# Fronts of four stages moved into the last turns of the stages ahead of them, and routing of one group moved back into the last stage

## What was changed

Each stage becomes an object that returns, for each engine, a list of parts (the front of its first group, or of its first two) and the rest of its program. A stage whose first parts were already begun leaves them out, and the stage ahead of it runs them at set places in its last turn. The stages concerned are linear attention, the first experts, the second cross attention and rotary attention. The barriers between stages stay. The parts wait for the buffers and banks that they share with the stage ahead, and the scores of the first two groups of the second cross attention use other banks. The routing of group 6 and the normalising of group 7 leave the end of rotary attention and stand at the start of the last stage. The loops of turns are written as one plain loop with the same order of turns. In the diff lines that are only indented differently are left out.

```diff
+    def run(self, begun, following):
+        def program(of, after):
+            first, go = of
+            if not begun:
+                for part in first:
+                    part()
+            go(after[0] if following else [])
...
+        nc.clear_and_free_semaphores(self.sems)
+        nc.all_engine_barrier()
+def part_of(after, k):
+    if after:
+        after[k]()
...
+        def turn(g, s, more, ahead, after):
             scores(g, s, 0)
             scores(g, s, 1)
...
             attend(g, 1)
             transpose_probs(g, 3)
+            if not more:
+                part_of(after, 0)
             attend(g, 2)
+            if not more:
+                part_of(after, 1)
             attend(g, 3)
             if not is_first(g):
...
                 pe.wait_ge(att.x_done, g)
-                def last(g):
+        def last(g, after):
             att.pe_OT(pe, g)
+            part_of(after, 2)
             att.pe_y(pe, g, W("x_wvT"))
...
+        def last(g, after):
+            att.act_copy_OT(act, g)
+            part_of(after, 2)
+            part_of(after, 3)
...
+        def turn(g, s, more, ahead, after):
             bsteps.start(g)
             find_shift(g, 0)
...
             if ahead:
                 moments_of_x(g + 2)
+            if not more:
+                part_of(after, 0)
             weigh_last(g, 0)
             find_shift(g, 2)
             if ahead:
                 normalise_x(g + 2)
+            if not more:
+                part_of(after, 1)
             weigh_last(g, 1)
             normalise(g, 0)
...
             normalise(g, 2)
             weigh_last(g, 3)
+            if not more:
+                part_of(after, 2)
             normalise(g, 3)
+            if not more:
+                part_of(after, 3)
             bsteps.end()
+        def last(g, after):
+            part_of(after, 4)
+            att.dve_add(dve, g, bias_added)
+            part_of(after, 5)
+            part_of(after, 6)
...
+def linear_attention(before):
...
+        def begin_zT():
+            pe.wait_ge(before.zT_copied, GROUPS)
+            pe_zT(pe, 0, z_ready, zT_copied, zT_ready)
+        def begin_project():
+            pe.wait_ge(rest_loaded, 32)
+            pe.wait_ge(before.qk_copied, GROUPS)
+            pe.wait_ge(before.exp_done[0], 2 * GROUPS)
+            project(0)
...
             att.pe_values(pe, g, s, 2)
+            if not more:
+                part_of(after, 0)
             att.pe_values(pe, g, s, 3)
+            if not more:
+                part_of(after, 1)
...
+        return [begin_zT, begin_project, lambda: values(0)], go
...
+        def begin_moments():
+            dve.wait_ge(before.att.x_done, 1)
+            moments_of_x(0)
+        def begin_norm():
+            dve.wait_ge(before.zT_ready, GROUPS)
+            normalise_x(0)
+        def begin_values():
+            dve.wait_ge(rest_loaded, 32)
+            front_4(0)
...
-                def turn(g, s, more, ahead):
+        def turn(g, s, more, ahead, after):
             bsteps.start(g)
             att.dve_weigh(dve, bsteps, g, 1)
             att.dve_weigh(dve, bsteps, g, 0)
+            if not more:
+                part_of(after, 0)
             if more:
                 front_2(g + 1, 1 - s)
...
             if more:
                 front_3(g + 1, 1 - s)
+            else:
+                part_of(after, 1)
             att.dve_weigh(dve, bsteps, g, 2)
             if ahead:
...
                 front_4(g + 1)
             att.dve_normalise(dve, bsteps, g, 1)
+            if not more:
+                part_of(after, 2)
             att.dve_weigh(dve, bsteps, g, 3)
             if ahead:
...
             att.dve_normalise(dve, bsteps, g, 3)
             bsteps.end()
+            if not more:
+                part_of(after, 3)
-                turns(dve, front, turn, lambda g: att.dve_add(dve, g, bias_added))
...
+        return [begin_moments, begin_norm, lambda: moments_of_x(1), lambda: normalise_x(1), lambda: front_2(0, 0),
+                lambda: front_3(0, 0), begin_values], go
...
+def experts_0(before):
...
+        def begin_zT():
+            pe.wait_ge(before.zT_copied, GROUPS)
+            pe_zT(pe, 0, z2_ready, zT_copied, zT_ready, Z2)
+        def begin_route():
+            pe.wait_ge(before.v_copied, GROUPS)
+            route(0, 0)
...
-                def turn(g, s, more, ahead):
+        def turn(g, s, more, ahead, after):
             for e in range(E0):
                 if e + 2 < E0:
...
                     if e == 7:
                         transpose_shares(g + 1, 1 - s)
+                else:
+                    part_of(after, e)
+        def go(after):
+            pe.wait_ge(weights_loaded, 32)
+            up(0, 0, 0)
+            up(0, 0, 1)
+            transpose_shares(0, 0)
+            turns(lambda g, s, more, ahead: turn(g, s, more, ahead, after), lambda g: part_of(after, E0))
-                turns(pe, front, turn, lambda g: None)
+        return [begin_zT, begin_route], go
...
+        def begin_moments():
+            dve.wait_ge(before.att.x_done, 1)
+            moments_1(0)
+        def begin_norm():
+            dve.wait_ge(before.zT_ready, GROUPS)
+            output_1(0)
+            moments_2(0)
...
-                def turn(g, s, more, ahead):
+        def turn(g, s, more, ahead, after):
             if more:
                 moments_1(g + 1)
+            else:
+                part_of(after, 0)
             for e in range(E0):
                 mix(g, s, e)
...
                     if e == 5:
                         shares(g + 1, 1 - s)
+                else:
+                    part_of(after, 1 + e)
-                turns(dve, front, turn, lambda g: None)
+        def go(after):
+            turns(lambda g, s, more, ahead: turn(g, s, more, ahead, after), lambda g: part_of(after, 1 + E0))
+        return [begin_moments, begin_norm, lambda: output_2(0), lambda: logits_less_peak(0), lambda: shares(0, 0)], go
...
+def cross_attention_1(before):
...
+        def begin_3(g):
+            scores(g, 0)
+            scores(g, 1)
+        def begin_4(g):
+            scores(g, 2)
+            scores(g, 3)
+        def begin_6():
+            scores(1, 0)
+            transpose_memory(0)
+        def begin_7():
+            scores(1, 1)
+            keys(0)
+        def begin_8():
+            scores(1, 2)
+            scores(1, 3)
+            values(0)
...
+        return [lambda: transpose_z(0), lambda: query(0), lambda: begin_3(0), lambda: begin_4(0), lambda: transpose_z(1),
+                lambda: query(1), begin_6, begin_7, begin_8], go
...
+        def begin_norm():
+            dve.wait_ge(before.residual_added, GROUPS)
+            normalise_x(0)
+            moments_of_x(1)
+        def begin_2():
+            find_best(0, 0)
+            find_best(0, 1)
+        def begin_3():
+            find_best(0, 2)
+            find_best(0, 3)
+        def begin_last():
+            find_best(1, 2)
+            find_best(1, 3)
+            values(0, 0)
...
+        return [lambda: moments_of_x(0), begin_norm, lambda: normalise_x(1), begin_2, begin_3, lambda: moments_of_x(2),
+                lambda: normalise_x(2), lambda: find_best(1, 0), lambda: find_best(1, 1), begin_last], go
...
+        def begin():
             layernorm_rstd(pool, norm0, 1e-5)
-                for g in range(GROUPS):
+            layernorm_rstd(pool, norm0 + 1, 1e-5)
+            gather(0)
+            layernorm_rstd(pool, norm0 + 2, 1e-5)
+        def go(after):
+            gather(1)
...
+def rotary_attention(before, routing):
...
+        def begin_zT():
+            pe.wait_ge(before.KX_ready, KX_DONE * GROUPS)
+            pe_zT(pe, 0, z_ready, zT_copied, zT_ready)
+        def begin_queries():
+            pe.wait_ge(before.VX_ready, GROUPS)
+            for k in range(2):
+                pe.wait_ge(before.scores_used[k], 2 * GROUPS)
+            project(0, 0)
+            project(0, 1)
+        def begin_keys():
+            project(0, 2)
+            project(0, 3)
...
         def last(g):
-                    r = g - 2
             att.pe_OT(pe, g)
-                    pe.wait_ge(routing.sent_ready, r)
-                    routing.pe_transpose(pe, r)
             att.pe_y(pe, g, W("b_woT"))
-                    routing.pe_gates(pe, r, bank[0])
-                    routing.pe_rank(pe, r, bank[0])
...
+        def begin_moments():
+            nc.vector.tensor_copy(maskneg16[:, :], C("maskneg")).then_inc(masks_ready, 1)
+            nc.vector.tensor_copy(spread16[:, :], C("spread")).then_inc(masks_ready, 1)
+            dve.wait_ge(before.att.x_done, 1)
+            moments_of_x(0)
+        def begin_norm():
+            dve.wait_ge(before.zT_ready, GROUPS)
+            normalise_x(0)
+        def begin_queries():
+            dve.wait_ge(before.att.logits_ready[1], 2 * (GROUPS - 1))
+            rotate(0, 0, 0)
...
-                def last(g):
```

(241 more changed lines are left out.)

2260 lines of the change are left out of this document (1061 added, 1199 removed).

## What the kernel has to compute

```python
x = x + L0_xattn(layernorm(x), ctx, ...)   # softmax cross attention, 257 keys a batch
x = x + L0_attn(layernorm(x), ...)         # causal linear attention, 16 heads of 8
x = L0_ffn(x, ...)                         # dense mixture: 8 experts, top-2 shares, returns x + mixed
x = x + L1_xattn(layernorm(x), ctx, ...)   # argmax key of each token, then 16 heads over the gathered memory
x = x + L1_attn(layernorm(x), ...)         # causal rotary attention, 16 heads
x = L1_ffn(x, ...)                         # top-1 routing with a capacity per expert, residual MLP
```

```python
idx = jnp.argmax(gates, axis=-1)
mask1 = jax.nn.one_hot(idx, E)
locations = jnp.cumsum(mask1, axis=0) - mask1          # rank of a token in its expert
mask1 = mask1 * (locations < capacity)
dispatched = jnp.einsum('sec,sm->ecm', dispatch, attn_out)
expert_out = gelu(dispatched @ inter_w + inter_b) @ output_w + output_b
out = res_mlp(attn_out) * coef[:, :1] + moe_out * coef[:, 1:] + residual
```

## Baseline

| what | value |
|---|---|
| median of 3 runs | 1109.68 us |
| the profiled execution | 1103.32 us, span 1101.4 us |
| mean granted TensorE clock (share of full speed) | 0.897 |
| busy: PE / DVE / ACT / POOL | 81% / 55% / 38% / 21% |

### Its profile

How to read it: one execution, slowest core, us unless ns; L and a number is a source line. 1 busy time by engine, 2 the same in 40 slices (tenths; PEclk the granted TensorE clock), 3 DMA queues, 4 the chain that set the end, 5 groups by cost and what they waited for, 6 DMA issues and landing times. The chain is left out here.

```text
span 1101.4 us, 32770 instructions
## 1 busy us (share of the span) xinstructions
PE 892.2 (81%) x13774; PEld 636.6 (58%) x13774; DVE 609.6 (55%) x2123; ACT 416.0 (38%) x710; POOL 232.8 (21%) x281
## 2 busy tenths in 40 slices
PE   5888677874999999999578887758888887698885
PEld 2455456663677777777145555635566666466564
DVE  3776357765566665563466666446777775220024
ACT  2444244431544544443043334424334432253330
POOL 2113021101111110100232113011244334200055
PEclk9999689997999999999588988979888887798998
DMA  7999511115000000000343342000000010222324
GB/s 279 352 366 318 208 43 45 44 44 164 1 1 1 1 1 1 1 2 1 103 153 94 89 121 64 6 22 23 13 23 24 23 29 25 72 82 80 102 74 89
DMA packets 47570, 87.69 MB, mean 80 GB/s; under 512 B 5696, under 2 KB 27456, under 8 KB 46912
## 3 DMA queue, kind: packets, MB, share of 16 engines
q1 hardware_dynamic: 44352, 79.30, 22.1%
q0 software_dynamic: 3072, 6.30, 2.2%
HBM read 70.10 MB, written 8.65 MB: 72 GB/s over the span
## 5 line engine op out<-in xcount | busy, mean ns | idle before, releaser
L1297 PEld LDWEIGHTS bank<-ew,f_hidden 128*128 128x128 f32 x1024 | 124.1, 192 | 29.7 <-issue 29.7
L193 POOL TENSOR_SCALAR variance<-moments 128x4 f32<-128x4 f32 x48 | 11.4, 238 | 585.9 <-DVE moments L172 585.9
L1355 ACT ACTIVATE f_hidden<-bank,small 128x512 f32<-128x512 f32 x128 | 87.2, 687 | 103.6 <-PE bank L1286 102.9
L1456 DVE SCALAR_TENSOR_TENSOR X<-bank,f_share,X 128x128 f32<-128x128 f32 x256 | 72.0, 344 | 95.6 <-PE bank L1297 95.6
L1297 PE MATMUL bank<-ew,f_hidden 128*128 128x128 f32 x1024 | 124.3, 275 | 0.0
L1286 PE MATMUL bank<-f_zT,ew 128*128 128x512 f32 x256 | 123.2, 605 | 0.0
L533 ACT ACTIVATE S<-S 128x512 f32<-128x512 f32 x64 | 40.4, 631 | 146.8 <-DVE S L518 146.8
L495 PE MATMUL bank<-KX,qT 32*32 32x128 f32 x2048 | 83.6, 307 | 4.6 <-issue 4.5
L495 PEld LDWEIGHTS bank<-KX,qT 32*32 32x32 f32 x2048 | 66.4, 121 | 17.2 <-issue 12.8
L514 DVE TENSOR_REDUCE top<-bank 128x16 f32<-128x512 f32 x64 | 44.2, 690 | 48.2 <-PE bank L495 46.9
L2286 ACT ACTIVATE f_hidden<-bank,small 128x512 f32<-128x512 f32 x64 | 43.4, 687 | 64.0 <-PE bank L2227 62.7
(11 more groups left out here) (208 smaller groups left out, 1709.3 us busy)
## 6 DMA issues: line engine op xcount, KB each, us to landing
keysT<-ctxT_dram SPq DMA_DIRECT2D x64, 514.0 KB, 5.8
c_keysN<-ctxN_dram SPq DMA_DIRECT2D x32, 512.0 KB, 6.1
VX<-V SPq DMA_DIRECT2D x64, 72.0 KB
f_w<-g_w_dram SPq DMA_DIRECT2D x16, 256.0 KB, 3.3
c_lastkeys<-lastkeys_dram SPq DMA_DIRECT2D x8, 256.0 KB, 8.2
ew<-f_w_dram SPq DMA_DIRECT2D x2, 1024.0 KB, 13.2
QX<-qT SPq DMA_DIRECT2D x32, 64.0 KB, 2.0
rowspace_dram<-zeros SPq DMA_DIRECT2D x8, 256.0 KB, 2.8
```

What stands on the lines that cost most here:

```text
L1297: mm = nc.tensor.matmul(bank[6 + k][:, t * D:(t + 1) * D], hidden[:, e % 4, f, t * P:(t + 1) * P], ew2[:, at:at + D], start=(f == 0), stop ...
L1355: nc.scalar.activation(hidden[:, e % 4, f, :], bank[2 + 2 * (e % 2) + f][:, :], ACT.Gelu, bias=W("f_b1")[:, 2 * e + f:2 * e + f + 1]).then ...
L1456: ins = nc.vector.scalar_tensor_tensor(out=x_tile(g, t), in0=bank[6 + k][:, t * D:(t + 1) * D], scalar=share[:, s, t, e:e + 1], in1=x_tile ...
```

## Expected

No single engine was taken to bound the whole kernel; at the seams, dependent fronts ran alone behind barriers. Gains of 11.5, 7, 16, 12 and 3 us sum to 49.5, less 4.5 for unseen waits: 1065 us, between 1049 and 1083.

## On the chip

Run time went down by 3.5%.

The kernel after the change took 1070.48 us (median of 4 runs, 1069.21 to 1070.88) against 1109.0 us before on the same chip: a ratio of 0.9653, 95% interval [0.9636, 0.9671], 38.5 us faster. The prediction was 1065 us, 1049 to 1083, a gain of 44.7 us from the median that it knew. The profiled execution after the change has a span of 1067.4 us (1101.4 before). The page hardly moves: the same 13774 matmuls, PE busy 884.1 us (892.2 before), mean granted TensorE clock 0.914 (0.897).

What follows compares the result with a forecast made beforehand.

Steps and rivals of the forecast that it cites:

- The main cause: At the seams between stages: dependent fronts run alone behind barriers; moved into last turns, mostly idle places, they give 49.5 us.
- this allowance: Over all seams: 4.5 us taken off the 49.5 us sum for waits in order that the prediction could not see.
- Linear attention: Last residual add to first logits: 16.6 - 5 = 11.5 us gained; inserted projection waits for late weights, a barrier stays.
- First experts: Before the routed experts: only 7 us of TensorE's idle time and halved clock return; VectorE's shares precede the last add.
- Second cross attention: Last mixing of experts to first logits: 34.5 - 18.5 = 16 us, after 12 matmuls, 3 stalls, 3.5 searches and barrier.
- Rotary attention: Last residual add to first logits: 18.9 - 7 = 12 us gained, since its projections lengthen a turn.
- The routing: Last barrier: most of TensorE's 9.77 us wait goes, but both groups' routing precedes the first expert's rows; about 3 us remain.
- The slower side: Fronts' early waits block last turns and late routing starves the last stage: about 1118 us, chance 0.02 slower.

## Afterwards

### Why the prediction was right, and which terms were off

**The main cause, that dependent fronts run beside the last turns and no longer alone behind barriers: right.** With all four fronts put back behind their barriers and the rest of the change kept, the kernel is at 0.9943 of the time before; with the fronts ahead it is at 0.9653 on one chip and 0.9745 on another. On one and the same chip the kernel took 1096.81 us with all fronts behind their barriers and 1067.15 us with the fronts ahead but for two late parts (worth some 5 us by the seams), 30 us less. At the four seams the fronts save 5.0, 2.1, 14.0 and 11.0 us, and the moved routing 5.7 us, 37.8 us together, where 38.5 us were measured on one chip and only 28 us on another. The prediction had 49.5 us for the same seams, 11.7 us too much, and took off 4.5 us for waits that it couldn't see. It was right in the mechanism; that its number held is owed in part to this allowance and to a wide range, which allowed any gain from 27 to 61 us.

**Linear attention, 11.5 us predicted, 5.0 us found: mis-sized.** The step that failed was to take 16.6 - 5: of the 16.6 us from the last residual add to the first logits all but 5 us were to be saved. The price of the inserted work was put at 5 us and measured 4.4 + 7.26 = 11.7 us. It has two halves. The last turn of the stage ahead, from its seventh to its eighth residual add, grew from 6.0 and 7.4 us to between 10.1 and 12.9 us: the projection waits for its late weights (0.97 us) and runs 1.98 us ahead of the last attend, and the values stand before the last output. TensorE after the change:

```profile
119.02 1.98 PE L1104 MATMUL bank<-zT,small 128*128 128x512 f32 x4 [0.97 <-DMA small<-small_dram]
120.94 0.64 PE L802 MATMUL bank<-c_keysN,c_probsT 128*32 128x128 f32 x16
...
122.70 1.30 PE L652 MATMUL bank<-small,zT 128*32 128x32 f32 x128
...
125.60 0.94 PE L496 MATMUL bank<-small,OT 128*128 128x128 f32 x7 [1.29 <-issue]
```

Then another 7.26 us pass from the last add to the first logits, where a barrier behind VectorE's own last work took 0.95 us at the next seam. The prediction counted "a barrier stays" and didn't ask what holds it. The DMA queue issued the spreading of queries and of values ahead of it:

```profile
127.97 2.50 SPq L659 DMA_DIRECT2D QX<-qT  x4
130.51 2.49 SPq L668 DMA_DIRECT2D VX<-V  x4
```

TensorE waited for that barrier until 134.53 us, 1.5 us after the last of these DMAs was issued. With the values' DMAs moved behind the barrier the way from the last add to the first logits took 4.95 us.

**First experts, 7 us predicted, 2.1 us found: the mechanism right, the size off.** The prediction named the chain of shares ahead of the last add, but gave it too little weight, and it counted last turns as mostly idle places. That turn, from its seventh to its eighth add, took 7.3 to 7.9 us without the front and 17.8 us with it; the way from there to the first down-projection fell from 21.5 to 9.2 us. So 10 of 12 us were handed back. In that turn TensorE waits for a step of VectorE, and VectorE then normalises for the new stage ahead of its own next step:

```profile
246.02 0.47 PE L613 MATMUL bank<-VX,ST 128*32 128x36 f32 x32 [2.44 <-DVE ST L571]
...
246.94 2.05 DVE L238 TENSOR_SCALAR f_Z<-Z,moments,rstd 128x128 f32<-128x128 f32 x4 [0.28 <-POOL rstd L249]
```

The halved clock didn't come back either: the first eight up-projections took 5.14 us before and 6.09 us after. With the shares alone moved behind the barrier 2.7 us more were gained, so that chain is a part of the loss and not all of it; the rest, 10.3 - 2.7 = 7.6 us, is put down to the normalising and routing in the last turn by what is left over; no run took it apart.

**Second cross attention, 16 us predicted, 14.0 us at its first logits: the sum right, two of its terms not.** The prediction put 12 us of inserted matmuls and 3 us of stalls into the experts' last turn and left 3.5 us for the last searches and the barrier. Measured between the two profiled executions, the way from the seventh bias add to the last mixing grew by only 10.3 us (48.9 to 59.2), a wait of 2.24 us for the first normalisation included, and 8.9 us were left behind the last mixing. There TensorE's scores and VectorE's searches wait for each other in turn, and then comes the barrier. TensorE after the change:

```profile
490.54 0.80 PE L1753 MATMUL bank<-const,Z 128*128 128x128 f32 x4 [2.24 <-DVE Z L238]
...
523.41 0.64 PE L1782 MATMUL bank<-keysT,qT 128*32 128x257 f32 x8 [0.82 <-DVE c_keyid L1976]
525.56 0.64 PE L1782 MATMUL bank<-keysT,qT 128*32 128x257 f32 x8 [1.50 <-DVE c_keyid L1976]
527.61 1.65 PE L652 MATMUL bank<-small,c_memoryT 128*32 128x8 f32 x128 [1.41 <-DVE c_keyid L1976]
```

In this pair the seam gave 15.3 us: the two errors, 4.7 us too much and 5.4 us too little, cancel, which is luck. With this front alone behind its barrier again, 13.7 us were lost at the first logits.

**Rotary attention, 12 us predicted, 11.0 us found: right.** The last turn ahead of it, from the sixth to the eighth add, grew by 5.3 us (29.8 to 35.1 in the mean), and from the last add to the first masks 2.3 us were left of 18.6.

**The routing, 3 us predicted, 5.7 us found: right in kind, too small.** The last stage starts 11.1 us sooner (40.1 instead of 51.2 us after the sixth add of rotary attention). Both groups' routing then stands before the first expert, with three residual items to fill the time, and 6.1 us of it go back: 31.0 instead of 24.9 us to the first expert's rows, with TensorE idle for 3.06 us. The waits for rows between the later experts are as before: in the traces the time from the first expert's rows to the last result was 77.9 us before and 76.3 to 80.8 us with the change, with no order in it. That the 5.7 us reach the end is not shown: in total time the kernels with the routing put back and with it moved came out alike (0.9749 and 0.9745 of the time before), where 5 us are about what the intervals leave open.

**The slower side** would have needed blocked last turns and a starved last stage together. Both occurred, with 4.4 and 10 us lost in two turns and 3.06 us of waiting for rows, and both were smaller than what the seams gave.

### What to carry to other kernels

When a front moves ahead of a barrier, price the barrier and not the hole: it opens when the last engine, the issuing DMA queue included, has finished its inserted work, so only what the next stage needs at once belongs ahead of it. Parts that nobody needs in the first microseconds (here the shares and the values' DMAs, 2.7 and 2.3 us) go first behind it. A turn whose steps already alternate between two engines is not idle room for a third chain: 12 us of front put into one came back as 10 us of longer turn. The experts' last turn, where TensorE is the bound, gave a better price: it grew by 10 us for 26 us less behind it. And measure a seam within one trace, from a milestone ahead to one behind.

### What the runs showed of the hardware that was not expected

- The stage that reads the context varies from execution to execution for the same code. From 30 to 60 us three of the eight traces moved 352 to 361 GB/s and the five others 297 to 306 GB/s. The DMA share and rate in windows of the kernel after the change (columns as above):

```profile
30.00:60.00 30.00, 24.99 (x325) 15.73 (x326) 23.59 (x77) 12.87 (x38) 12.20 (x10) 1.00 0.98 361
60.00:90.00 30.00, 26.38 (x321) 16.53 (x319) 23.24 (x87) 14.48 (x41) 7.62 (x10) 1.00 0.99 373
```

  and of the kernel with the routing put back, which is the same code up to there:

```profile
30.00:60.00 30.00, 20.98 (x263) 13.03 (x256) 24.30 (x64) 11.14 (x32) 12.28 (x10) 0.91 0.83 306
60.00:90.00 30.00, 26.68 (x308) 16.47 (x308) 20.29 (x74) 11.53 (x33) 4.87 (x6) 0.87 0.89 323
```

  It ended at 127.3 us in one and at 139.3 us in the other. Experiments on one chip fell on both sides, so it is not the chip alone; what sets the lower rate wasn't tried.
- The barrier at the end of rotary attention, where indirect DMAs come last, takes longer than one behind compute. In the kernel after the change the last indirect DMA of GpSimd ended at 900.21 us and the next stage's first VectorE work began at 903.50 us, 3.3 us later, where a barrier behind VectorE's own last work took 0.95 us. In all eight traces 3.3 to 3.4 us pass from that last indirect DMA to the next stage's first work. Whether the indirect DMAs or something else of that stage make the difference wasn't tried.
- The same 32 matmuls of logits took 1.08 us before and 1.93 us after at the start of the second cross attention, where the granted clock of the first 7.3 us was 1.00 and 0.71. The Trainium skill ("TensorE: Matmul & The Clock Gate", section "What's actually happening") says that the gate has only two levels, 1.2 and 2.4 GHz. The two durations, a factor of 1.8 apart, agree with that, and a value such as 0.71 is then a mean over a stretch with both.
